# K and V of the first eight token tiles summed four tiles at a time, weight quarter by weight quarter, with the decode starting later

## The diff under test

Units 0 to 7 get a PSUM bank each for K and for V (kfirst_bank, vfirst_bank; banks come back into use as they are read out) and SBUF room for eight K and six V results (kfirst, vfirst). TensorE goes quarter by quarter over the contraction for up to four, later five, tiles, and kv of these units comes after unit 4. Tile 0 of x is sent first, tiles 0 to 3 in halves, and the weight quarters are issued only once tile 0 has landed. VectorE normalises the first half of the columns of tiles 0 to 3 (ln_norm_lead) and copies all of the second transposed halves. Tile 4 and the next are sent after the first V quarter rather than the third; the second column block of the weights is issued after tile 5 rather than 4, the third after unit 7 is summed. The indices of decode tiles 0 and 1 are sent after tiles 5 and 7. The lists of planes start at 2 and not 8, and grow by 2 in units 5 and 6 instead of by 1 in units 4 to 6: PL_A is 2, 2, 4, 6, 9 at units 3 to 7 where it was 8, 9, 10, 11, 14, and every later entry of every list is lower by 5 (the last of PL_A 393 for 398, PL_D 748, 793, 838 for 753, 798, 843). The total stays at 891.

```diff
@@ -77,15 +78,14 @@
 
 
 def planes_by_unit():
-    out, n = [], PL_PRO
+    out, n = [], 2
     for u in range(NU):
-        if u >= 4:
-            n += 1 if u < 7 else (4 if u % 5 == 0 else 3)
+        if u >= 5:
+            n += 2 if u < 7 else (4 if u % 5 == 0 else 3)
         out.append(n)
     return out
 
 
-PL_PRO = 8
 KW = 8
 PL_A = planes_by_unit()
 PL_Q = [PL_A[-1] + 13 * (g + 1) // 8 for g in range(2 * H)]
@@ -201,7 +201,10 @@
         esA.close()
 
         esS = contextlib.ExitStack()
-        sb(esS, "pad_s0", [128, 3, DC, 512], BF16)
+        sb(esS, "pad_s0", [128, 2, DC, 512], BF16)
+        kfirst = sb(esS, "kfirst", [128, 8, 512], BF16)
+        vfirst = sb(esS, "vfirst", [128, NVF, 4, 129], BF16)
+        sb(esS, "pad_s2", [128, 992], BF16)
         xt12 = [sb(esS, f"xt{i}", [128, D], F32) for i in (1, 2)]
         sb(esS, "pad_s1", [128, 3, DC, 512], BF16)
         xt3 = sb(esS, "xt3", [128, D], F32)
@@ -250,7 +253,8 @@
         qbank = [ps_o, pp[0], pp[1]]
         kvbank = [ps_o, pp[0], pp[1]]
         obank = [pp[1], ps_o]
-        kbank = [pp[0], kvb[2], kvb[3]]
+        kfirst_bank = [kvb[2], kvb[3], pp[0], pp[1], kvb[0], kvb[2], pp[0], kvb[2]]
+        vfirst_bank = [kvb[2], kvb[3], pp[0], pp[1], kvb[1], kvb[3], pp[1], kvb[3]]
         ps_u = kvb[4][:].bitcast(BF16).rearrange("p (a b) -> p a b", a=8)
         dbank = [kvb[4], pp[0], pp[1], ps_o, kvb[0], kvb[1], kvb[2], kvb[3]]
 
...
@@ -414,8 +421,13 @@
 
         def ln_stats(vector, t):
             x_t = xts[x_slot(t)]
-            vector.wait_ge(s_x[x_slot(t)], 16 * x_round(t))
+            if t < 4:
+                vector.wait_ge(s_xl[t], 16)
+            else:
+                vector.wait_ge(s_x[x_slot(t)], 16 * x_round(t))
             for c in range(4):
+                if t < 4 and c == 2:
+                    vector.wait_ge(s_x[t], 16)
                 vector.bn_stats(st6[:, c, :], x_t[:, c * 512 : (c + 1) * 512])
             vector.drain()
             vector.bn_aggr(mv[:], st6[:])
...
                                         ALU.mult, ALU.mult).then_inc(s_rs, 1)
 
+        def ln_norm_lead(vector, t):
+            x_t, xn = xts[x_slot(t)], xns[xn_slot(t)]
+            if t >= 3:
+                vector.wait_ge(s_t, 2 * (t - 2))
+            vector.tensor_scalar(xn[:, 0:1024], x_t[:, 0:1024], mv[:, 0:1], rstd[:, t % 2 : t % 2 + 1],
+                                 ALU.subtract, ALU.mult).then_inc(s_n0, 1)
+
         def ln_norm_act(scalar, t):
             x_t, xn = xts[x_slot(t)], xns[xn_slot(t)]
             scalar.wait_ge(s_rs, t + 1)
             if t >= 3:
                 scalar.wait_ge(s_t, 2 * (t - 2))
...
-
-        def k_mm(tensor, u, nxt=None):
+            return vfirst_bank[u] if u < 8 else kvbank[(2 * (u - 8) + 1) % 3]
+
+        def k_buf(u):
+            return kfirst[:, u, :] if u < 8 else kbuf[u % 2][:]
+
+        def v_buf(u):
+            return vfirst[:, u % NVF, :, :] if u < 8 else vbuf[u % 2][:]
+
+        def k_first(tensor, u, c):
+            if c == 0:
+                if u == 4:
+                    tensor.wait_ge(s_sc8, 1)
+                elif u in (5, 6):
+                    tensor.wait_ge(s_ve, (1, 3)[u - 5])
+                elif u == 7:
+                    tensor.wait_ge(s_ke, 6)
+                tensor.wait_ge(s_xa, u + 1)
+            elif c == 2:
+                tensor.wait_ge(s_xb, u + 1)
+            if u == 0:
+                tensor.wait_ge(s_wk0[c], 16)
+            for dc in range(4 * c, 4 * c + 4):
+                i = tensor.matmul(k_bank(u)[:], xT(u, dc), wk_bf[:, 0, dc, :],
+                                  start=(dc == 0), stop=(dc == DC - 1))
+            if c == 3:
+                i.then_inc(s_k, 1)
+
+        def v_first(tensor, u, c):
+            if c == 0:
+                if u < 4:
+                    tensor.wait_ge(s_ke, u + 1)
+                elif u > 4:
+                    tensor.wait_ge(s_ve, (2, 4, 6)[u - 5])
+            if u == 0:
+                tensor.wait_ge(s_wv0[c], 16)
+            for dc in range(4 * c, 4 * c + 4):
+                i = tensor.matmul(v_bank(u)[:], xT(u, dc), wv_bf[:, 0, dc, :],
+                                  start=(dc == 0), stop=(dc == DC - 1))
+            if c == 3:
+                i.then_inc(s_v, 1)
+
+        def k_mm(tensor, u):
             t, j = unit(u)
-            if u < 8:
-                tensor.wait_ge(s_xa, t + 1)
-                tensor.wait_ge(s_xb, t + 1)
-                if u >= 3:
-                    tensor.wait_ge(s_ke, u - 2)
-            elif u > 8:
+            if u > 8:
                 tensor.wait_ge(s_ve, u - 1)
             if t >= OT and j == 0:
...
@@ -628,28 +670,31 @@
         with nc.Block() as blk:
             @blk.sync
             def _(sync):
-                sync.dma_start(out=lut_s[:], in_=lut16).then_inc(s_lut, 16)
-                sync.dma_start(out=xts[0][:], in_=xb[0:128, :]).then_inc(s_x[0], 16)
-                sync.dma_start(out=eye_sb[:], in_=eye_in).then_inc(s_eye, 16)
-                sync.dma_start(out=dk_sb[:], in_=dkc).then_inc(s_dk, 16)
-                sync.dma_start(out=xts[1][:], in_=xb[128:256, :]).then_inc(s_x[1], 16)
-                dec_idx(sync, 0)
-                for t in (2, 3):
-                    sync.dma_start(out=xts[t][:], in_=xb[t * 128 : (t + 1) * 128, :]).then_inc(s_x[t], 16)
-                sync.wait_ge(s_wv0[2], 16)
+                for t in range(4):
+                    sync.dma_start(out=xts[t][:, 0:1024],
+                                   in_=xb[t * 128 : (t + 1) * 128, 0:1024]).then_inc(s_xl[t], 16)
+                    sync.dma_start(out=xts[t][:, 1024:2048],
+                                   in_=xb[t * 128 : (t + 1) * 128, 1024:2048]).then_inc(s_x[t], 16)
+                    if t == 0:
+                        sync.dma_start(out=lut_s[:], in_=lut16).then_inc(s_lut, 16)
+                        sync.dma_start(out=eye_sb[:], in_=eye_in).then_inc(s_eye, 16)
+                    elif t == 2:
+                        sync.dma_start(out=dk_sb[:], in_=dkc).then_inc(s_dk, 16)
+                sync.wait_ge(s_wv0[0], 16)
                 for t in range(4, OT):
-                    sync.wait_ge(s_xn, 2 * (t - 3))
+                    sync.wait_ge(s_n0, t - 3)
+                    sync.wait_ge(s_n1, t - 3)
                     sync.dma_start(out=xts[t % 4][:],
                                    in_=xb[t * 128 : (t + 1) * 128, :]).then_inc(s_x[t % 4], 16)
-                    if t == 4:
-                        dec_idx(sync, 1)
+                    if t in (5, 7):
+                        dec_idx(sync, (t - 5) // 2)
                 kd = 0
                 for u in range(4, NU):
                     p, r = OT + (u - 28) // 4, (u - 28) % 4
                     if u == 12:
                         sync.dma_start(out=bq_sb[:], in_=bq).then_inc(s_bq, 16)
...
@@ -718,6 +763,7 @@
                 for i in range(8):
                     gpsimd.memset(ebase[:, i : i + 1], float(2.0 ** (38 - 4 * i)))
                 gpsimd.drain().then_inc(s_cst, 1)
+                gpsimd.wait_ge(s_x[0], 16)
                 for c in range(4):
                     gpsimd.dma_start(out=wk_bf[:, 0, 4 * c : 4 * c + 4, :],
                                      in_=wk[0, :, c * 2048 : (c + 1) * 2048]).then_inc(s_wk0[c], 16)
@@ -727,16 +773,14 @@
                                      in_=wv[0, :, c * 2048 : (c + 1) * 2048]).then_inc(s_wv0[c], 16)
                 for j in range(1, 4):
                     if j == 1:
-                        gpsimd.wait_ge(s_x[0], 32)
-                    elif j == 3:
-                        gpsimd.wait_ge(s_xn, 2 * OT)
+                        gpsimd.wait_ge(s_x[1], 32)
+                    elif j == 2:
+                        gpsimd.wait_ge(s_kv, 8)
                     for c in range(4):
                         gpsimd.dma_start(out=wk_bf[:, j, 4 * c : 4 * c + 4, :],
                                          in_=wk[j, :, c * 2048 : (c + 1) * 2048]).then_inc(s_wk[j], 16)
                     if j == 1:
...
@@ -785,50 +829,38 @@
                 scalar.wait_ge(s_lut, 16)
                 scalar.copy(lut_b[:], lut_s[:]).then_inc(s_lb, 1)
                 scalar.wait_ge(s_cst, 1)
-                ln_root(scalar, 0)
-                ln_norm_act(scalar, 0)
-                own_evict_a(scalar, 0)
-                own_evict_b(scalar, 0)
-                ln_root(scalar, 1)
-                ln_norm_act(scalar, 1)
-                own_evict_a(scalar, 1)
-                own_evict_b(scalar, 1)
+                for t in range(4):
+                    ln_root(scalar, t)
+                    ln_norm_act(scalar, t)
+                    own_evict_a(scalar, t)
                 scalar.wait_ge(s_sc8, 1)
                 for p in range(8):
                     scalar.reg_load(rsc[p], sc8[0:1, p : p + 1].bitcast(I32))
-                dec_act(scalar, 2)
-                ln_root(scalar, 2)
-                ln_norm_act(scalar, 2)
-                ln_root(scalar, 3)
```

(198 more changed lines are left out.)

9 lines of the change are left out of this document (3 added, 6 removed).

## What the kernel has to compute

```python
def reference(x, Wq, bq, Wk, bk, Wv, bv, Wo, bo, lut, gate_idx, up_idx, down_idx):
    # x is (2, 4096, 2048) float32; 16 heads of 128
    xn = layernorm(x)                                    # no scale, no shift, eps 1e-5
    Q = relu(xn @ Wq.T + bq) * decay                     # decay[n] = exp(-n / 4096)
    K = relu(xn @ Wk.T + bk) * decay
    V = xn @ Wv.T + bv
    KV = einsum('bhnd,bhne->bhde', K, V)                 # over all 4096 tokens
    Z = 1 / (einsum('bhnd,bhd->bhn', Q, K.sum(tokens)) + 1e-6)
    attn = (Q @ KV) * Z @ Wo.T + bo
    gate, up = xn @ lut[gate_idx].T, xn @ lut[up_idx].T  # 16-entry table, 5504 hidden
    ffn = (silu(gate) * up) @ lut[down_idx].T
    return x + attn + ffn
```

## Baseline

| | before |
|---|---|
| time, median of 3 runs (us) | 2090.08 |
| the profiled execution's own time (us) | 2089.45 |
| its span, slowest core (us) | 2086.8 |
| spans of the 8 cores (us) | 2084.4 to 2086.8 |
| PE busy (us, share) | 2052.5, 98% |
| ACT busy | 1864.1, 89% |
| DVE busy | 1801.6, 86% |
| granted TensorE clock, mean of a core | 0.997 to 1.000 |
| share of the chain that ended last: PE | 90% |

### One profiled run, no edit

The page is one execution under the profiler, slowest core; times in us unless marked ns, Lnnn a source line. Parts: engine busy times, 40 slices in busy tenths (PEclk is TensorE's granted clock), DMA queues, the critical chain, the costliest instruction groups (busy, mean ns, idle before and its releaser), DMA issues.

```text
span 2086.8 us, 30831 instructions; the slowest of 8 cores (2084.4 to 2086.8 us)
## 1 busy us (share of the span) xinstructions
PE 2052.5 (98%) x10049; PEld 952.4 (46%) x10049; DVE 1801.6 (86%) x2237; ACT 1864.1 (89%) x1166; POOL 172.4 (8%) x289
## 2 busy tenths in 40 slices
PE   5999999999999999999999999999999999999998
PEld 2444444444444444444444444444444444444443
DVE  4668888898999888998988898899898989989897
ACT  5799999899999899998899889999898989888896
POOL 1200000000000000001000000000001012111111
PEclk9999999999999999999999999999999999999999
DMA  9992143333444433449343454545444668778763
GB/s 222 197 197 76 67 122 122 102 119 113 131 132 122 116 103 116 132 133 188 97 138 132 144 170 142 162 151 153 161 151 153 161 207 227 221 197 227 209 186 111
DMA packets 150527, 313.49 MB, mean 150 GB/s; under 512 B 76386, under 2 KB 76514, under 8 KB 146146
## 3 DMA queue, kind: packets, MB, share of 16 engines
q1 hardware_dynamic: 110770, 176.25, 27.3%
q0 software_dynamic: 39600, 135.28, 26.3%
HBM read 253.82 MB, written 74.97 MB: 158 GB/s over the span
## 4 chain that ended last, share of the span: by engine, by line
PE 90%; DVEq 3%; DVE 2%; ACT 2%; DMA 1%; issue 1%; ACTq 0%; POOL 0%; POOLq 0%
PE kvb L1015 24%; PE pp L531 13%; PE pp L513 13%; PE kvb L1043 7%; PE ps_o L513 6%; PE ps_o L531 6%; PE pp L1015 5%; PE pp L996 3%; PE pp L1043 3%; PE kvb L1029 2%; DVEq L406 2%; PE ps_o L996 2%; PE ps_o L1043 1%; DMA wk_bf<-wk 1%; ACT pln L368 1%; PE kvb L567 1%
## 5 line engine op out<-in xcount | busy, mean ns | idle before, releaser
L368 ACT ACTIVATE pln<-gi,bi 128x2048 uint16<-128x2048 bf16 x870 | 1689.3, 1996 | 150.9 <-DVE wdec L407 150.4
L407 DVE TENSOR_TENSOR wdec<-wdec,pln 128x2048 uint16<-128x2048 uint16 x903 | 1106.2, 1225 | 118.4 <-ACT pln L368 39.1
L1015 PE MATMUL kvb<-xown,wring 128*128 128x512 bf16 x2304 | 506.7, 379 | 0.0
L1015 PEld LDWEIGHTS kvb<-xown,wring 128*128 128x128 bf16 x2304 | 223.7, 98 | 262.5
L531 PE MATMUL pp<-wv_bf,xmid 128*128 128x512 bf16 x1024 | 231.5, 379 | 0.0
L513 PE MATMUL pp<-wk_bf,xmid 128*128 128x512 bf16 x1024 | 231.3, 379 | 0.0
L1043 PE MATMUL kvb<-w3r,hT 128*128 128x512 bf16 x820 | 201.0, 379 | 0.0
L337 POOL DMA_DIRECT2D gi<-gidx x110 | 69.4, 631 | 1542.1 <-ACT pln L368 1142.5
L531 PEld LDWEIGHTS pp<-wv_bf,xmid 128*128 128x128 bf16 x1024 | 100.3, 98 | 120.7
L513 PEld LDWEIGHTS pp<-wk_bf,xmid 128*128 128x128 bf16 x1024 | 96.9, 98 | 105.8
L1043 PEld LDWEIGHTS kvb<-w3r,hT 128*128 128x128 bf16 x820 | 80.2, 98 | 96.7
(11 more groups left out here) (120 smaller groups left out, 1621.5 us busy)
## 6 DMA issues: line engine op xcount, KB each, us to landing
gi<-gidx POOLq DMA_DIRECT2D x110, 512.0 KB, 4.3
wring<-wh SPq DMA_DIRECT2D x86, 512.0 KB, 3.8
wh<-wdec POOLq DMA_DIRECT2D x67, 512.0 KB, 3.9
xt<-xb SPq DMA_DIRECT2D x32, 1024.0 KB, 7.8
wh<-wdec SPq DMA_DIRECT2D x60, 512.0 KB, 3.7
w3r<-wh SPq DMA_DIRECT2D x41, 512.0 KB, 8.5
gi<-gidx SPq DMA_DIRECT2D x19, 512.0 KB, 7.7
wk_bf<-wk POOLq DMA_DIRECT2D x16, 512.0 KB, 31.3
```

Source lines behind the costliest of these rows:

```text
L368: scalar.activation(out[:], gi[k % 2][:].bitcast(BF16), AF.Abs, bias=bi8[:, p : p + 1], scale=rsc[p]).then_inc(s_pl, 1)
L407: vector.tensor_tensor(wdec[k % 2][:], wdec[k % 2][:], pln[(7 * k + m) % NS][:], ALU.min).then_inc(s_mn, 1)
L1015: i = tensor.matmul(bank[g % 6][:], wring[k % 3][:, dc * 128 : (dc + 1) * 128], xown[:, dc, h2 * 512 : (h2 + 1) * 512], start=(dc == 0), s ...
```

## A guess before measuring

The prediction took TensorE, busy for 98% of the span, to bound the kernel. From 2090.1 us it subtracted 13 for the prologue and added 11 for the end, giving 2088 us, range 2081 to 2096.

## Timing with the edit

The edit cost 1.2% of the run time.

The changed kernel takes 2114.25 us, the median of 4 runs (2112.14 to 2116.71), against 2089.66 us for the kernel before on the same chip: a ratio of 1.0117, 95% interval 1.0101 to 1.0133, or 24.6 us more.

What follows compares the result with a forecast made beforehand.

Steps and rivals of the forecast that it cites:

- 13 us gained in the prologue: Units 0 to 7: filling waits for weight quarters with other tiles and sending tiles 4 to 7 earlier gains 10 to 16 us.
- 11 lost at the end: Fourth output quarter: five deferred planes at about 2.1 us each cost some 10.5 us, 11 with a cooler clock.
- K of four tiles is done at about 36 us: Prologue: the K sums of four tiles, interleaved to fill waits for quarters, are complete at about 36 us.
- Tiles 4 to 7 are sent earlier: Prologue: sending these tiles earlier shortens the wait for them, whose transposes were still waited for at 78.6 us before.
- V with unit 4 to about 66 us: Prologue: V follows its weight quarters and, unit 4 included, is done at about 66 us, before 74.7.
- Units 5 to 7 end at 87 to 93 us: Prologue's last units: with their transposes, and ScalarE making planes between two roots, they end at 87 to 93 us.
- the planes between two roots: Units 5 to 7: ScalarE makes decode planes between two tiles' square roots; included in the 87 to 93 us, without separate size.
- 64 us for work and the other 38 for waiting: Prologue before the change: of 102.5 us, TensorE's work takes 64 us and some 38 are waits for tiles and K quarters.
- The strongest way to the other side: Prologue's new order stalls and gains only 5 us, decode takes all 11: 2096 us; slower by over 0.2% had chance 0.23.

## Looking back

### Why the prediction was wrong

The prediction was 2088 us: 13 us gained in the prologue (units 0 to 7), 11 lost at the end. It was 2114.25. The loss came as forecast. The step that failed is the gain: the prologue ended 5.3 us later on the slowest core (unit 8 at 107.8 us for 102.5; 3.5 us later in the median of the cores) and not 13 earlier, and a wait of 2.5 to 4.0 us was added behind it.

**The main cause of the measured 24.6 us is the decode backlog, and it was sized right.** The change lets five planes of the weight decode slip from the prologue into the fourth output quarter, where VectorE has no slack. From the rows of before (14 us of VectorE for a last tile of six planes, 13 for one of seven) the prediction took 2.1 us a plane and 11 us in all. With the planes made up in the hidden chunks the changed kernel took 2102.94 us for 2114.25, 11.3 less. With only the planes deferred in the kernel before it took 2103.29 us for 2090.12, 13.2 more. PE's waits for decoded tiles at the end are 13.8 us where they were 2.8, and the 60 matmuls behind them took 15.9 us for 13.1.

**"K of four tiles is done at about 36 us" failed, and this alone makes 9.4 of the some 18 us between forecast and measured end of the prologue.** It was 45.4 us. PE took the first K quarter at 22.6 us (17.8 before), as the weights now wait for tile 0. Behind it lay 64 matmuls and the transposes of three tiles, 16.5 us of work even at the higher clock: that leads to 39 us without any wait, so the estimate was short of TensorE's own work. The rest is some 3.5 us in which these ran at the slower pace, and 2.9 us of waits for tiles. A tile is prepared by VectorE's statistics, ScalarE's square root (the root), the normalisation, PE's transposes and the copy of their result. The waits have their cause in VectorE's queue: the statistics of tiles 2 and 3 start at 26.8 and 33.5 us with no wait for data, each behind the copy of the tile before it, and the copy waits for transposes in PE's queue, for tile 1 those placed behind the first K quarter. One tile takes about 6.7 us round this ring of VectorE, ScalarE and PE, and filling waits for weights with other tiles works only as fast as the ring turns. Issuing the weights at once brought the first quarter to 16.8 us and made things worse, 2122.19 us: PE then waited 9.2 and 7.8 us for tiles 1 and 3.

**"Tiles 4 to 7 are sent earlier" was true, and for tile 4, the first that PE wanted, worth nothing.** Tile 4 is issued at 39.1 us for 43.7, and its statistics start at 50.30 us for 50.28. It took 11.2 us to land for 6.6; tile 5 and the V quarters were under way beside it, and the DMA share from 40 to 50 us is 1.01. In the kernel before PE wanted tile 4 only at 63.0 us. The new order wants it at 51.7, and waits 4.1 us.

**"V with unit 4 to about 66 us" became 76.6 (before 74.5), and its size was luck.** From K's end the prediction gave it 30 us, and it took 31.2. But it was to follow the V quarters, and PE waited for none of them. It waited 4.1 us for tile 4 and 2.3 for tile 5. Tile 5 had landed by 54.9 us, but its statistics stood behind K4's eviction and started at 64.0, and its root stood behind V0's eviction and ran at 70.5.

**"Units 5 to 7 end at 87 to 93 us" gave them 21 to 27 us, and they took 31.2.** Their six sums, two tiles of transposes and all the kv are 24.4 us of work at the higher clock, so the low end held less than that. PE waited 3.5 us for tile 6, whose root stood behind two planes, and most of the rest is matmuls at the slower pace. Moving the three places of tiles 5 and 6 brought unit 8 from 107.1 to 104.1 us (medians) and the time from 2114.61 to 2110.76, on a base with plain copies for the DMA transposes; 3.0 us came back as a wait for tile 7. The intervals of the two times overlap, so the traces carry this finding more than the times do. The prediction had seen the planes between two roots, but put only part of it into the sum, and nothing for the evictions.

**What it missed altogether lies behind the prologue.** The new K and V buffers lie where the third column block of K's weights goes, so that block, and V's behind it, is held back until unit 7 is summed: they are issued at 115.7 us, for 55.4 before. The DMA engines idle from 87 to 110 us and then have all of it to do beside the decode's indices. VectorE waits 8.1 us for those, K's eviction stands behind, and PE loses 2.5 to 4.0 us by core. With V's third block issued once tile 7 had landed, the wait fell to 0.8 us at most, and the time to 2108.85 in the median.

Matmuls at the slower pace are part of both kernels. In the changed one V5 took 5.1 us for 3.45 after the waits for tiles 5 and 6, and the first four matmuls behind the last wait took 1.66 us where they took 0.86 before, that is 415 ns each, for 215. The granted clock was 0.66 from 80 to 90 us, a mean of stretches at 1.2 and at 2.4 GHz. The Trainium skill, in "TensorE: Matmul & The Clock Gate" under "Part 1: The HAM clock gate", gives 426.7 ns from start to start of such matmuls at the lower level and 215.7 at the higher; the trace agrees at the higher and is 3% below at the lower.

Over the prologue this made no difference between the kernels, and it corrects a reading. The prediction took 64 us for work and the other 38 for waiting. But PE's waits up to unit 8 sum to 27.5 us before and 33.5 after; outside them it took 75.0 and 74.3 us, some 10 us over the 64 in both. So there was less waiting to fill than the prediction thought, and the lateness of unit 8 is waits. Up to the end of the four K sums the change was still 2.9 us ahead (45.4 for 48.3). From there to unit 8 it took 62.4 us for 54.2, with 10.1 us of waits for 4.9.

In sum, for the slowest core: 5.3 us at the start of unit 8, 4.0 behind it, 11.0 of waits at the end and 2.8 of slow matmuls make 23.1 of the 23.6 us of span. The strongest way to the other side that the prediction named, 2096 us, had the right mechanism (a root behind planes, tile 4 late) but still granted the prologue 5 us of gain.

Left open: which share of the prologue's lateness is the ring of one tile after another and which is TensorE's order. A kernel with all three repairs together was not tried, so that they add up is argued from the trace and not shown.

### What to carry to other kernels

Work that a change defers must be followed to the stage that has to make it up: where that stage is already waited for, be it for 2.8 us, every deferred microsecond of its engine can come back, as it did here, and its slack is found by looking at the last stage and not at the average share. An earlier transfer is a gain only if it lands earlier and is wanted then. When matmuls of several tiles are interleaved to fill a wait, first add up the work that is left once the last input is there, and then go down every other engine's queue and ask what stands ahead of the next tile's preparation: tile 5's statistics ran at 59.4 us for 64.0 once they stood ahead of an eviction.

### What the runs showed of the hardware

With x sent in halves and the weights issued at the same time from GpSimd's queue, the tiles came much later than whole tiles had in the kernel before: tile 1 complete at 24.1 us for 18.0, tile 3 at 45.9 for at most 34.1, at a DMA share of about 1 in both. The Trainium skill, in "DMA: Bandwidth & Descriptors" under "Queues, rings and completion order", says that each DMA engine takes its queues in turn, a packet at a time. By that rule a queue whose packets are shorter gets fewer bytes in its turn, which would fit. The two kernels also differ in the order of the small transfers and of the indices, and no run here changed the length of the rows alone, so it isn't shown.

With the weights held back, the second half of tile 0 landed at 9.5 us. In the kernel that differs only in issuing the weights at once it landed at 9.0, and the whole tile at 9.0 in the kernel before: holding them back gave tile 0 nothing. What it helped were the tiles behind: tile 1 had landed by 16.5 us for 24.1, tile 3 by 33.5 for 45.9.
